# Layer 0's subtraction shared with ScalarE and GpSimd in every second unit, and a new order of steps in layers 1, 2, 4 and 6

## The diff under test

- Layer 0, odd units (`by_pool`): ScalarE copies the scores from PSUM to SBUF, which frees the PSUM slot; VectorE takes the maximum from that copy; GpSimd adds the negated maximum in place, and ScalarE's exponential waits for GpSimd. Even units stay as they were.
- Norm of layer 1, first sequence: stats at step 12 instead of 13, apply at 13 instead of 14; its turn at step 16 instead of 15, and the four hidden matmuls of layer 1 at steps 17 to 20 instead of 16 to 19.
- Layer 2: the second sequence's norm turn one step later, its ten values and the shifts at steps with k % 4 in (1, 2), from 10 to 30, instead of at steps 12 to 22, one after another; every unit's mix four steps after its scores instead of three, and both `heads_out` one step later.
- Layers 4 and 6: `mix_values` of a step stands ahead of `turn_heads` and `project_tile` of that step.

```diff
--- before.py
+++ after.py
@@ -171,18 +171,18 @@
                 do("exp", l, *units[k - 1], slots[k - 1], k - 1)
             if l == 0 and 1 <= k < n + 1:
                 do("normalise", l, *units[k - 1], k - 1)
-            if k == 8 + late:
+            if k == 8 + late - (l == 0):
                 norm_stats(l + 1, 0)
-            if k == 9 + late:
+            if k == 9 + late - (l == 0):
                 norm_apply(l + 1, 0)
+            if lag < k < n + lag + 1 and l:
+                do("mix_values", l, *units[k - lag - 1], k - lag - 1, gen())
             if k >= 5 and k % 2 and l:
                 s, _, t = units[k - 4]
                 do("turn_heads", l, s, t, gen())
             if l and k >= late and (k - late) % 2:
                 s, _, t = units[k - late]
                 do("project_tile", l, s, t, gen())
-            if lag < k < n + lag + 1 and l:
-                do("mix_values", l, *units[k - lag - 1], k - lag - 1, gen())
             if lag < k < n + lag + 1 and not l and (k - lag - 1) % 2:
                 s, _, t = units[k - lag - 1]
                 do("mix_tile", s, t, k - lag - 1, gen())
@@ -225,8 +225,8 @@
     for s in range(NS):
         do("media_norm", s)
     small_attention(0, {2: (lambda: do("media_turn", 0, gen()), lambda: do("media_turn", 1, gen())),
-                        15: (lambda: norm_turn(1, 0),), 16: (lambda: hidden(1, 0, 0, 0),), 17: (lambda: hidden(1, 0, 0, 1),),
-                        18: (lambda: hidden(1, 0, 0, 2),), 19: (lambda: hidden(1, 0, 0, 3),)})
+                        16: (lambda: norm_turn(1, 0),), 17: (lambda: hidden(1, 0, 0, 0),), 18: (lambda: hidden(1, 0, 0, 1),),
+                        19: (lambda: hidden(1, 0, 0, 2),), 20: (lambda: hidden(1, 0, 0, 3),)})
     norm(1, 1)
 
     do("ffn_out", 0, gen())
@@ -244,7 +244,7 @@
         return G0 if k < half + 2 else G1
 
     units = [(s, h, t) for s in range(NS) for h in range(H1) for t in range(NT)]
-    n, half = len(units), H1 * NT
+    n, half, rest = len(units), H1 * NT, values1(1) + [("shifts1", 1)]
     norm_turn(2, 0)
     for step in values1(0):
         do(*step, gen())
@@ -258,20 +258,18 @@
             norm_stats(2, 1)
         if k == 4:
             norm_apply(2, 1)
-        if k == half // 4:
+        if k == half // 4 + 1:
             do("norm_turn", 2, 1, spare(k))
-        if 0 <= k - half // 4 - 4 < 10:
-            do(*values1(1)[k - half // 4 - 4], spare(k))
-        if k == half // 4 + 14:
-            do("shifts1", 1, spare(k))
-        if k == half + 3:
+        elif k > half // 4 and k % NT in (1, 2) and rest:
+            do(*rest.pop(0), spare(k))
+        if k == half + 4:
             do("heads_out", 0, G1)
         if k == half + 9:
             norm_stats(3, 0)
         if k == half + 10:
             norm_apply(3, 0)
-        if 3 <= k < n + 3:
-            do("mix_values1", *units[k - 3], k - 3, (G1, G0)[units[k - 3][0]])
+        if 4 <= k < n + 4:
+            do("mix_values1", *units[k - 4], k - 4, (G1, G0)[units[k - 4][0]])
         if k % NT == 0 and k + NT < n:
             do("queries1", *units[k + NT][:2], spare(k))
         if 2 <= k < n + 2:
@@ -283,7 +281,7 @@
             do("logits", 3, 0, spare(k))
         if 0 <= k - half - 14 < 3:
             gates(3, 0, k - half - 14)
-        if k == n + 3:
+        if k == n + 4:
             do("heads_out", 1, G0)
         if n < k < n + 5:
             hidden(3, 0, (k - n - 1) // 2, *((0, 1), (2, 3))[(k - n - 1) % 2])
@@ -542,6 +540,7 @@
         sums_set = signal("sums_set")
         context_set = signal("context_set")
         unit_max = signal("unit_max")
+        less_ready = signal("less_ready")
         gate_exp = signal("gate_exp")
         high_part = signal("high_part")
         low_part = signal("low_part")
@@ -578,6 +577,10 @@
         def ctxT(s, a=0, n=KEYS):
 
             return ctx_pad[:, s, PAD + a:PAD + a + n]
+
+        def by_pool(l, k):
+
+            return l == 0 and k % 2 == 1
 
         def by_head(l, k):
 
@@ -1051,6 +1054,11 @@
                              scale=scaled[:, 0:1], bias=scaled[:, 1:2])
                 last.then_inc(*free[i].mark("tq", s, k, h))
 
+            def less_max(l, s, hf, t, i, k):
+                if by_pool(l, k):
+                    act.wait_ge(*filled[i].at("sc", l, s, hf, t))
+                    f(unit_probs[k % 4].rearrange("p (r j) -> p r j", r=2), scores_of(i), ACT.Copy).then_inc(*free[i].mark("sc", l, s, hf, t))
+
             def exp(l, s, hf, t, i, k):
                 if by_head(l, k):
 
@@ -1060,7 +1068,10 @@
                                  ACT.Exp, bias=nmax[:, k % 4, h:h + 1])
                     last.then_inc(*free[i].mark("sc", l, s, hf, t))
                     return
-                act.wait_ge(*reader_did("sc", l, s, hf, t))
+                if by_pool(l, k):
+                    act.wait_ge(*less_ready.at(l, s, hf, t))
+                else:
+                    act.wait_ge(*reader_did("sc", l, s, hf, t))
                 f(unit_probs[k % 4], unit_probs[k % 4], ACT.Exp).then_inc(*exp_ready.mark(l, s, hf, t))
 
             def turn_probs(l, s, hf, t, k, r, i):
@@ -1156,7 +1167,7 @@
                 last.then_inc(*free[i].mark("cy", s, c, stage, half))
 
             parts = dict(norm_turn=norm_turn, repeat_context=repeat_context, head_norm=head_norm, head_root=head_root,
-                         turn_queries=turn_queries, exp=exp,
+                         turn_queries=turn_queries, exp=exp, less_max=less_max,
                          turn_probs=turn_probs, values0=values0, turn_heads=turn_heads, hidden=hidden, media_turn=media_turn,
                          split_tokens=split_tokens, split_weights=split_weights,
                          values1=values1, queries1=queries1, softmax1=softmax1,
@@ -1237,6 +1248,13 @@
                 nc.gpsimd.tensor_tensor(mmv[:, s, 3:4], mmv[:, s, 2:3], half_power[0:KEYS, 0:1], ALU.pow)\
                     .then_inc(*mrstd_ready.mark(s))
 
+            def less_max(l, s, hf, t, i, k):
+                if by_pool(l, k):
+                    pool.wait_ge(*unit_max.at(l, s, hf, t))
+                    pr = unit_probs[k % 4].rearrange("p (h k) -> p h k", h=8)
+                    nc.gpsimd.tensor_tensor(pr, pr, nmax[:, k % 4, :].unsqueeze(2).broadcast_to([128, 8, KEYS]), ALU.add)\
+                        .then_inc(*less_ready.mark(l, s, hf, t))
+
             def normalise(l, s, hf, t, k):
                 pool.wait_ge(*rsum_ready.at(l, s, hf, t))
                 pr = unit_probs[k % 4].rearrange("p (h k) -> p h k", h=8)
@@ -1244,7 +1262,7 @@
                     .then_inc(*probs_ready.mark(l, s, hf, t))
 
             parts = dict(norm_stats=norm_stats, norm_again=norm_again, media_norm=media_norm, add_bias=add_bias,
-                         normalise=normalise, clear_keys0=clear_keys0, sum_columns=sum_columns, project_heads=project_heads)
+                         normalise=normalise, less_max=less_max, clear_keys0=clear_keys0, sum_columns=sum_columns, project_heads=project_heads)
             pool.memset(half_power[:], -0.5).then_inc(consts_ready.sem, 1)
             pool.memset(ctx_pad[:, :, 0:PAD], 0.0)
             pool.memset(ctx_pad[:, :, PAD + KEYS:], 0.0).then_inc(consts_ready.sem, 1)
@@ -1334,10 +1352,14 @@
                     .then_inc(*free[i].mark("q0", s, k))
 
             def less_max(l, s, hf, t, i, k):
-                dve.wait_ge(*filled[i].at("sc", l, s, hf, t))
-                sc = scores_of(i).rearrange("p r (j k) -> p r j k", j=4)
+                if by_pool(l, k):
+                    dve.wait_ge(*reader_did("sc", l, s, hf, t))
+                    sc = unit_probs[k % 4].rearrange("p (h k) -> p h k", h=8)
+                else:
+                    dve.wait_ge(*filled[i].at("sc", l, s, hf, t))
+                    sc = scores_of(i).rearrange("p r (j k) -> p r j k", j=4)
                 v.tensor_reduce(nmax[:, k % 4, :], sc, AX, ALU.max, negate=True).then_inc(*unit_max.mark(l, s, hf, t))
-                if not by_head(l, k):
+                if not by_head(l, k) and not by_pool(l, k):
                     dve.wait_ge(*unit_max.at(l, s, hf, t))
                     nm = nmax[:, k % 4, :].rearrange("p (r j) -> p r j", r=2).unsqueeze(3).broadcast_to([128, 2, 4, KEYS])
                     v.tensor_tensor(unit_probs[k % 4].rearrange("p (r j k) -> p r j k", r=2, j=4), sc, nm, ALU.add)\
```

## The computation

```python
# layer 0: 16 heads of 64, query and key normalised by head
attn = softmax(einsum('bhqd,bhkd->bhqk', q, k) / sqrt(64))      # 77 keys
x = x + gate * (einsum('bhqk,bhkd->bhqd', attn, v) @ Wu.T + bu)
# layer 1
x = x + gate * (relu(norm(x) @ W1 + b1) @ W2 + b2)
# layer 2: 8 heads of 128 over the tokens and the context together
kv = concatenate([norm(x), norm(ctx)]) @ Wkv + bkv
x = x + gate * (softmax(q @ k.T / sqrt(128)) @ v @ Wo + bo)
# layers 4 and 6: 16 heads of 8 over the 77 keys, then a projection
# layers 3 and 7: 8 experts; layer 5: three cycles of a small coupling net
```

## Baseline

| | before |
|---|---|
| time, median of 3 runs | 1520.28 us (1518.12 to 1522.57) |
| the profiled execution's own time | 1514.04 us |
| its span in the profile | 1512.2 us |
| TensorE matmuls busy | 1392.6 us (92%) |
| VectorE busy | 788.0 us (52%) |
| ScalarE busy | 737.0 us (49%) |
| GpSimd busy | 125.1 us (8%) |
| units of layer 0, 78 to 100 us: TensorE / VectorE / ScalarE / GpSimd busy | 19.8 / 21.3 / 11.2 / 9.2 us of 22 |
| end of layer 0, 100 to 122 us: the same, and granted TensorE clock | 15.8 / 18.3 / 9.0 / 10.1 us of 22, clock 0.85 |
| layer 2 of the first pair, 160 to 400 us: TensorE busy | 231.6 us of 240 |

### Its profile

One profiled execution on the slowest core, in us unless ns is written; L12 is line 12 of the kernel. 1 busy time (PEld: TensorE's weight loads), 2 busy tenths in 40 slices (PEclk: granted clock), 3 DMA queues, 4 the chain that ended last, 5 costly groups with the idle time before them and its releaser, 6 DMA issues.

```text
span 1512.2 us, 26336 instructions
## 1 busy us (share of the span) xinstructions
PE 1392.6 (92%) x8852; PEld 1134.5 (75%) x8852; DVE 788.0 (52%) x2099; ACT 737.0 (49%) x1510; POOL 125.1 (8%) x115
## 2 busy tenths in 40 slices
PE   6996899999999988999979888999999999899998
PEld 5685567777898765879947856677779987567898
DVE  4794444554433846753357825445544357475532
ACT  3752455555643454454447434555555344544443
POOL 1042100000000001100011410000000100020000
PEclk9998999999999999999989999999999999999999
DMA  5002000000000200000000020000000020000000
GB/s 202 1 1 111 1 1 1 1 1 1 1 2 4 109 1 1 5 1 15 2 16 1 2 112 1 1 2 1 1 1 1 1 112 2 1 1 1 1 8 8
DMA packets 4038, 27.88 MB, mean 18 GB/s; under 512 B 1054, under 2 KB 1344, under 8 KB 2880
## 3 DMA queue, kind: packets, MB, share of 16 engines
q1 hardware_dynamic: 3184, 22.55, 3.8%
q10 hardware_dynamic: 720, 3.59, 0.6%
HBM read 25.09 MB, written 1.05 MB: 17 GB/s over the span
## 4 chain that ended last, share of the span: by engine, by line
issue 65%; PE 22%; DVE 7%; POOL 3%; ACT 2%; DMA 0%; DVEq 0%; SPq 0%; POOLq 0%; ACTq 0%
PE psum L660 20%; PE psum L694 2%; DVE nmax L1339 2%; DVE rsum L1348 1%; POOL rs L1204 1%; POOL arenaD L1219 1%; ACT arenaB L997 1%; DVE arenaA L1566 1%; POOL x L1231 1%; DVE xn L1303 1%; ACT arenaA L997 1%; DVE arenaA L1564 0%; DMA mask<-in_mask_dram 0%; DVE kh L1572 0%; DVE x L1371 0%
## 5 line engine op out<-in xcount | busy, mean ns | idle before, releaser
L660 PEld LDWEIGHTS psum<-moe,arenaA 128*128 128x128 f32 x2048 | 237.8, 193 | 8.3 <-issue 1.9
L660 PE MATMUL psum<-moe,arenaA 128*128 128x128 f32 x2048 | 240.2, 276 | 2.2 <-DVE gt L1448 1.4
L997 ACT ACTIVATE arenaB<-psum 128x512 f32<-128x512 f32 x448 | 168.0, 426 | 122.5 <-PE psum L694 122.2
L997 ACT ACTIVATE arenaA<-psum,vec 128x512 f32<-128x512 f32 (+1 forms) x208 | 125.4, 613 | 159.4 <-PE psum L660 159.1
L660 PE MATMUL psum<-arenaD,arenaB 128*128 128x128 f32 (+2 forms) x1440 | 189.2, 279 | 12.7 <-ACT arenaB L997 12.2
L660 PEld LDWEIGHTS psum<-arenaD,arenaB 128*128 128x128 f32 (+1 forms) x1440 | 171.4, 191 | 23.5 <-issue 8.9
L1419 DVE CUSTOM_DVE_ANT_0 probs<-psum,shift 128x589 f32<-128x589 f32 x128 | 98.8, 772 | 164.8 <-PE psum L660 162.4
L997 ACT ACTIVATE probs<-probs,nmax 128x589 f32<-128x589 f32 x128 | 100.8, 787 | 170.9 <-DVEq L1422 170.9
L1396 DVE SCALAR_TENSOR_TENSOR x<-psum,gt,x 128x128 f32<-128x128 f32 x256 | 72.1, 345 | 211.5 <-PE psum L660 211.5
L694 PE MATMUL psum<-w_first,probs 128*128 128x128 f32 (+2 forms) x1120 | 159.7, 273 | 8.1 <-POOL probs L1243 3.1
L660 PE MATMUL psum<-parts 128*128 128x512 f32 x672 | 166.6, 398 | 0.0
(11 more groups left out here) (200 smaller groups left out, 1758.2 us busy)
## 6 DMA issues: line engine op xcount, KB each, us to landing
moe<-in_w_moe_dram SPq DMA_DIRECT2D x4, 4096.0 KB, 12.6
moe<-in_w_folds_dram SPq DMA_DIRECT2D x3, 1024.0 KB, 10.0
w_l<-in_w_l_dram ACTq DMA_DIRECT2D x1, 1372.0 KB, 12.7
x<-in_x_dram SPq DMA_DIRECT2D x4, 256.0 KB, 3.7
out_dram<-x SPq DMA_DIRECT2D x4, 256.0 KB, 2.1
w_rest<-in_w_rest_dram ACTq DMA_DIRECT2D x1, 768.0 KB, 8.6
w_first<-in_w_first_dram ACTq DMA_DIRECT2D x1, 596.0 KB, 5.3
w_second<-in_w_second_dram ACTq DMA_DIRECT2D x1, 512.0 KB, 6.6
```

The source lines that it names most:

```text
L660: return nc.tensor.matmul(out, lhsT, rhs, start=start, stop=stop, skip_group_check=shared)
L997: return nc.scalar.activation(out, in_, func, **kw)
```

## Forecast, written ahead of the run

TensorE and VectorE were taken as nearly full in layer 0 where the change acts, TensorE as the bound elsewhere. 1520.3 - 13.6 + 1 - 2 = 1505.7; predicted 1505.5 us, range 1497 to 1514 us.

## On the chip

The edit saved 1.7% of the run time.

The changed kernel takes 1494.87 us in the median (1490.09 to 1496.68) against 1519.62 us (1518.12 to 1522.57) for the kernel before: 24.8 us less, a ratio of 0.983 with an interval of 0.9802 to 0.9857. The profiled execution took 1494.7 us, its span is 1492.9 us. One of the eleven executions of the kernel before that were timed beside the last two experiments took 1807.73 us at a granted clock of 0.746; it is left out of every median given here.

What follows compares the result with a forecast made beforehand.

Steps and rivals of the forecast that it cites:

- I take 2 us in all: Layers 2, 4 and 6: later mix, spread values and mix ahead shorten short waits for ScalarE's copies, 2 us gained.
- TensorE's wait of 6.24 us a pair for layer 1's norm, with slow matmuls behind it: Turn of layer 1's rows: 5.5 us of wait and about 1.3 us of slow matmuls go, 13.6 us in both pairs.
- The lighter VectorE most of the rest: Layer 0: one 0.80 us subtraction less every second unit gives most of the 5.5 us beyond the two moves' 5 us.
- The longer chain of an odd unit: Layer 0: 1.14 us more per odd unit should stay hidden; if shown in 16 pairs of units, +18 us.
- the 1 us taken back for the end of layer 0: Drain of layer 0: odd units take longer there, so 1 us is added back to the time.
- The mix ahead in layers 4 and 6: Layers 4 and 6: the mix loses a little cover, the heads gain it; counted within the 2 us in all.

Runs made afterwards that it cites:

- the last two experiments: The kernel before with the mix ahead in layers 4 and 6, 1522.75 us; the changed kernel with all layer 0 subtractions back on VectorE, 1490.56 us.

## Looking back

### Why the direction was right and the size was not

The forecast was 1505.5 us, 14 us faster, with 1497 us as the lowest; the kernel took 1494.87 us, 24.8 us faster. **The main cause of the gain is layer 2**, which the forecast had nearly left out: its part of the change, put alone into the kernel before, took 1500.99 us against 1518.53 us, 17.5 us of the 24.8, and in the traces the stretch of layer 2 (from the norm of its first sequence to that of layer 3's second) shortened from 242.9 to 234.8 us in each pair, 16.2 us in both.

- **The step that failed: "I take 2 us in all"** for layer 2's later mix and spread values and the mix ahead in layers 4 and 6. The mechanism named, short waits for ScalarE's copies, was right for layer 2; the term was far too small. It was set against the 20.2 us that these waits sum to over all layers. Asked for layer 2 alone, the same list has 3.9 us a pair in six waits of the mix for the copies of the turned probabilities, and 1.4 us in three waits for copies of values: 5.3 us a pair, 10.6 us in both. With the change both rows are gone, against 2.4 us a pair of new waits. The runs took layer 2's gain apart. With only the mix and the output of the heads one step later, layer 2 shortened by 4.3 us a pair: most of it whole waits, and 1.8 us from 30 steps that lost about 0.05 us each (mostly from 2.80 to 2.75 us), of which the list showed nothing. With only the values kept out of the steps that compute queries, at almost the same density, it shortened by 2.3 us a pair: a step with both had taken 5.18 us, since both went to one PSUM slot that ScalarE emptied behind an exponential, and took 3.6 to 3.7 us without the value. These two make 6.6 of the 7.9 us a pair that layer 2's part gives alone. The remaining 1.3 us has its place in the trace, though no run had it alone, and looks like the same kind of clash: the turn of the second sequence's rows also stood in a step with queries, which waited 1.10 us behind ScalarE's copy of it, and with the turn one step later the two steps concerned took 6.75 us instead of 8.17 us.
- **TensorE's wait of 6.24 us a pair for layer 1's norm, with slow matmuls behind it, goes by the earlier norm and the later turn: right, and near in total, in part by luck.** 12.6 us were forecast after a deduction of 1 us; the two traces of before and after show 12.9 us, 6.8 us in the first pair and 6.1 us in the second. But the terms were 5.5 us of wait and 1.3 us of slow matmuls, and TensorE's idle time in layers 0 and 1 fell only from 16.7 to 13.4 us, while its busy time fell from 88.1 to 84.8 us in the first pair and from 88.8 to 86.2 us in the second, as the granted clock rose from 0.95 to 1.00 and 0.98. The turn went back by more than the one unit that was counted: it had stood ahead of the last unit's scores and of a mix of two units, and now stands behind both (in the trace of after they start at 114.58 and 116.48 us, the turn at 119.36 us). Over all profiled kernels layers 0 and 1 take 104.6 us a pair in the old form (mean of ten stretches, 103.0 to 105.6) and 99.2 us in the new (four stretches, 98.1 to 99.8), 5.4 us a pair or 10.7 us. A part of the wait moved: after the turn TensorE stands 1.24 us for GpSimd and 2.30 us for ScalarE.
- **"The lighter VectorE most of the rest": wrong.** With every subtraction given back to VectorE and the earlier norm and later turn kept, the kernel took 1490.56 us, and layers 0 and 1 took 99.4 and 99.1 us, where the changed kernel's took 98.1 and 99.5 us. The two moves in the order of steps are the cause; the copy on ScalarE and the addition on GpSimd gain nothing measured.
- **The longer chain of an odd unit (copy and addition in place of one subtraction, 1.14 us) stays hidden: right.** Units of layer 0 keep their beat of 5.46 us for two in both traces (98.20 to 103.66 us after, 105.51 to 110.97 us before). Nor does the 1 us taken back for the end of layer 0 show: TensorE's two waits behind the turn are 1.24 and 2.30 us with the shared subtraction, and 2.33 and 1.24 us with every subtraction on VectorE.
- **The mix ahead in layers 4 and 6: the loss was missed.** The forecast had the mix lose a little cover, and it does, but priced no fall of the clock. The order saves 0.8 us a pair in layer 4, of which some 0.4 us goes again in the stretch behind it, and the end of layer 6 grows from 26.9 to 31.4 us, since TensorE drops to 1.2 GHz for 10.2 us there. Alone, this order made the kernel slower, 1522.75 against 1518.17 us. The changed kernel without it took 1489.69 us, though the intervals of the two overlap. The six profiled stretches with the mix ahead all had 3.4 or 10.2 us at half clock at that place, of the ten with the mix behind only one had, 3.4 us. That the order brings the fall is shown by these runs; that it does so by the slightly longer waits of TensorE (0.72 to 0.82 us, before 0.60 to 0.71 us) is argued, not shown.

The sum in the traces: 16.2 (layer 2) + 12.9 (layers 0 and 1) + 1.6 (layer 4) - 9.1 (end of layer 6) = 21.6 us. The traces differ by 19.3 us, so 2.3 us were lost elsewhere; the largest part is layer 7 of the first pair, 107.2 against 105.6 us. The median of before lies 5.6 us above its profiled execution, which makes up the 24.8 us.

### What to carry to other kernels

Ask the list of waits for the stage that a change touches, and not for the whole span: layer 2's share alone was 5.3 us a pair against the 2 us taken for everything. Then price the stage by its beat, the distance between the same instruction of two steps, and look at the steps that are longer than the others; this shows also what every step loses a little of and what no list has. Where two producers of one step share a buffer slot, the second pays for the reader's whole place in its engine's order; moved to another step, a value still cost its 0.8 us here, and only the 0.7 us of the clash went. Try each part of a joint change alone: here one part cost time and one brought nothing that could be measured, under a gain that hid both.

### What the runs showed of the hardware

TensorE's granted clock fell to half for 3.4 to 10.2 us at the end of layer 6 though no wait near it was over 1.3 us and the engine was busy 27.6 of 32 us there; the stretch with such a fall was longer by 1.8 us (28.7 against 26.9 us, 3.4 us at half clock) to 4.5 us (31.4 against 26.9 us, 10.2 us at half clock). The Trainium skill, page "TensorE: Matmul & The Clock Gate", section "A second HAM failure mode: psum-queue depth-cycling", tells of a kernel whose short idle times between groups of matmuls made the clock swing; the rows here are in line with that. The length of the fall differed between pairs of one execution of the same code (3.4 and 10.2 us). The times of whole executions go with the granted clock: 17 executions of the kernel before on one chip took from 1512.0 us, at a mean granted clock of 0.985, to 1526.8 us, at 0.971. Away from such falls a stretch repeats closely: layer 2 took 234.79 and 234.77 us in the two pairs of one execution.
